# A selective-scan decoder: the three states whose delta\*u\*B GpSimd makes become 4, 8 and 12

## What was changed

The set `POOL_B` is (4, 8, 12) in place of (4, 7, 11), and `DBS_BEHIND`, which says behind which `mul_c` GpSimd makes each product, follows it: each is still made behind `mul_c` of three states earlier. The number of instructions of each kind is the same. States 7 and 11 get a copy of B and a product on VectorE; states 8 and 12 get none, and have their products placed by ScalarE at the end of its steps 7 and 11 where 7 and 11 had theirs at the end of its steps 6 and 10.

```diff
-POOL_B = (4, 7, 11)
+POOL_B = (4, 8, 12)
 VEC_B = [n for n in range(NST) if n not in POOL_B]
 NPB, NVB = len(POOL_B), len(VEC_B)
-DBS_BEHIND = {4: 1, 7: 4, 11: 8}
+DBS_BEHIND = {4: 1, 8: 5, 12: 9}
```

## The computation

```python
xc = silu(conv(xp));  dt, B, C = split(xc @ Wx);  delta = softplus(dt @ Wdt + bdt)
def step(h, inp):                         # 16 states n for each of 256 channels
    u_t, d_t, b_t, c_t = inp
    dA = exp(d_t[:, :, None] * A)
    h = dA * h + (d_t * u_t)[:, :, None] * b_t[:, None, :]
    return h, einsum('bdn,bn->bd', h, c_t)
y = scan(step) + u * Dp
```

## Baseline

| what | before |
|---|---|
| median of 3 runs | 990.9 us (988.42 to 991.39) |
| the profiled execution: time, span | 988.62 us, 986.8 us |
| granted TensorE clock, mean | 0.932 |
| busy: TensorE, VectorE, ScalarE, GpSimd | 833.5, 671.8, 560.9, 487.1 us |
| L1246 scan on VectorE, x320 | 370.5 us, mean 1201 ns |
| L1239 product on VectorE, x260 | 164.9 us, mean 679 ns |
| L957 decay on ScalarE, x320 | 206.9 us, mean 702 ns |
| L967 copy of B on ScalarE, x130 | 76.9 us, mean 592 ns |
| L974 copy of GpSimd's product on ScalarE, x60 | 35.1 us, mean 595 ns |
| L1558 product on GpSimd, x30 | 71.9 us, mean 2397 ns |
| L1551 product with C on GpSimd, x160 | 376.4 us, mean 2359 and 2364 ns |

### Its profile

The page is one execution under the profiler, slowest core; times in us unless marked ns, Lnnn a source line. Parts: engine busy times, 40 slices in busy tenths (PEclk is TensorE's granted clock), DMA queues, the critical chain, the costliest instruction groups (busy, mean ns, idle before and its releaser), DMA issues.

```text
span 986.8 us, 7949 instructions
## 1 busy us (share of the span) xinstructions
PE 833.5 (84%) x2330; PEld 369.7 (37%) x2330; DVE 671.8 (68%) x818; ACT 560.9 (57%) x892; POOL 487.1 (49%) x215
## 2 busy tenths in 40 slices
PE   6488769997999497998979797897978779799997
PEld 2133223444673142333323242333333237444442
DVE  0599996433401789989998999999989746342212
ACT  3787461001235787776878687677866634344444
POOL 1587763000000688978798887988788600000000
PEclk9799879997999798998999899899979999799999
DMA  6455330500000455554545455444454320000000
GB/s 229 141 171 178 112 116 25 206 1 11 1 1 3 165 186 172 161 144 148 177 165 161 151 181 174 158 152 160 142 159 128 109 116 2 1 1 0 1 0 21
DMA packets 52266, 106.77 MB, mean 108 GB/s; under 512 B 6432, under 2 KB 6560, under 8 KB 51456
## 3 DMA queue, kind: packets, MB, share of 16 engines
q1 hardware_dynamic: 51648, 104.23, 32.3%
q10 hardware_dynamic: 576, 2.04, 0.5%
HBM read 105.07 MB, written 1.18 MB: 108 GB/s over the span
## 4 chain that ended last, share of the span: by engine, by line
PE 36%; issue 18%; POOL 16%; DVE 15%; ACT 10%; DMA 4%; SPq 0%; POOLq 0%; DVEq 0%; ACTq 0%
DVE arena L1246 8%; POOL KE_mid L1551 7%; PE bank L789 6%; POOL arena L1551 6%; PE bank L811 6%; DVE bank L1239 3%; PE bank L631 3%; DMA ffw<-stored_rows 3%; PE bank L626 3%; ACT ffw L957 2%; POOL DBS L1558 2%; PE bank L673 2%; PE bank L465 2%; PE bank L847 2%; PE bank L720 1%
## 5 line engine op out<-in xcount | busy, mean ns | idle before, releaser
L1246 DVE TENSOR_TENSOR_SCAN arena<-ffw,bank 128x512 f32<-128x512 f32 x320 | 370.5, 1201 | 22.7 <-ACT bank L974 19.6
L1551 POOL TENSOR_TENSOR arena<-arena,ffw 128x1024 f32<-128x1024 f32 x80 | 188.2, 2359 | 71.9 <-DVE arena L1246 71.7
L957 ACT ACTIVATE ffw<-arena,negA 128x504 f32<-128x504 f32 x320 | 206.9, 702 | 22.5 <-DVE arena L1246 22.3
L1551 POOL TENSOR_TENSOR KE_mid<-arena,ffw 128x1024 f32<-128x1024 f32 x80 | 188.2, 2364 | 43.3 <-DVE arena L1246 43.1
L1239 DVE TENSOR_TENSOR bank<-arena,bank 128x512 f32<-128x512 f32 x260 | 164.9, 679 | 35.3 <-ACT bank L967 35.3
L495 PE MATMUL bank<-KE_mid,const 128*128 128x512 f32 x320 | 155.0, 623 | 26.9 <-POOL KE_mid L1551 26.9
L495 PE MATMUL bank<-arena,const 128*128 128x512 f32 x320 | 159.6, 642 | 21.4 <-POOL arena L1551 21.3
L967 ACT ACTIVATE bank<-ffw 128x512 f32<-128x512 f32 x130 | 76.9, 592 | 74.5 <-DVE bank L1239 37.8
L495 PEld LDWEIGHTS bank<-arena,const 128*128 128x128 f32 x320 | 64.2, 206 | 112.6 <-issue 74.0
L495 PEld LDWEIGHTS bank<-KE_mid,const 128*128 128x128 f32 x320 | 59.8, 196 | 118.1 <-issue 64.1
L465 PE MATMUL bank<-arena,wconv 128*128 128x512 f32 (+3 forms) x160 | 71.5, 599 | 9.9 <-DVE arena L1230 5.0
(11 more groups left out here) (189 smaller groups left out, 966.7 us busy)
## 6 DMA issues: line engine op xcount, KB each, us to landing
ffw<-stored_rows SPq DMA_DIRECT2D x320, 256.0 KB, 3.6
ffw<-in_w SPq DMA_DIRECT2D x4, 2048.0 KB, 11.5
wconv<-in_conv_w SPq DMA_DIRECT2D x5, 512.0 KB, 4.9
late<-in_late SPq DMA_DIRECT2D x10, 256.0 KB, 4.0
early<-in_early ACTq DMA_DIRECT2D x4, 499.0 KB, 5.7
pio<-in_pin SPq DMA_DIRECT2D x1, 1024.0 KB, 10.2
pio<-in_pout SPq DMA_DIRECT2D x1, 1024.0 KB, 12.0
stored_rows<-rows SPq DMA_DIRECT2D x10, 64.0 KB, 2.9
```

The costliest lines, as they stand in the source:

```text
L957: last = A(o, d, ACT.Exp, scale=negA[h][:, c * NST + n:c * NST + n + 1])
L1246: V.tensor_tensor_scan(H[n % H_RING][:, c], DA[:, n % DA_RING, c], DBU[:, c], 0.0, ALU.mult, ALU.add).then_inc(scan_done, 1)
L1551: G_.tensor_tensor(G[n % G_RING], H[n % H_RING], CS[n % ROW_RING].unsqueeze(1).broadcast_to([P, CH, HALF]), ALU.mult).then_inc(g_ready, 1)
```

## Measured

Four runs of the changed kernel took 976.06 to 981.77 us, median 978.49 us, against 991.12 us for the kernel before (four runs).

A forecast was written before the change was run, and what follows sets the result against it. VectorE, busy almost without a gap, was taken to bound the scan stages, so only its idle time could be won. Eight waits at 0.7 us gave 5.6 us, less about 1 us for stage boundaries: 986.0 us, range 981 to 991.5.

The forecast's parts named there:

- VectorE waits for ScalarE's placing, not for GpSimd: Before state 11's scan, VectorE waits for ScalarE to place GpSimd's product: 8 times, 19.6 us in all.
- State 12 has a product and a scan more of VectorE's time: Before state 12's placing, VectorE gets about 3.5 us more work, ScalarE about 1.9 us more.
- State 8 brings a new wait of 0.6 us: Just ahead of the silu block, VectorE waits some 0.6 us for state 8's placing; silu starts about 0.9 us later.
- 0.7 us a stage, eight times, 5.6 us: State 12's scan starts near 653.2 instead of 653.9, 0.7 us won a stage; over eight waits 5.6 us.
- Eight waits: VectorE's waits before state 11's scan, one per stage, counted as 8 and 19.6 us in all.
- About 1 us lost at the stage boundaries: At stage boundaries, where copies already wait for row loads, about 1 us is taken off the gain.
- The slower case that was named: Silu starts later than reckoned; VectorE waits 0.6 us before state 8 and 2.2 before state 12: about 5 us more, 996 us.

## Review

### Why the prediction was right in its mechanism and too small in its size

The main cause of the measured outcome: VectorE, which sets the pace of the scan stages (from the third stage to state 12 of the last it is busy 402.6 of 429.8 us, TensorE 366.0), stood idle for 2.0 to 3.2 us once in nine of the ten stages, before the scan of state 11, until ScalarE placed GpSimd's product. The change cuts that idle time from 22.2 to 11.3 us, and this is most of its gain, 978.5 us against 991.1 us. In eight of the nine stages ScalarE is late there because its program has just gone through four silu and two table loads, 5.1 us; in the last stage, which has no silu block, its program has about 5 us of keys and values there (read from the order of the program; no run took these out). That the place of the hand-over in ScalarE's order is the cause was shown by leaving the states at 4, 7 and 11 and only letting ScalarE place state 11 first in its step, ahead of 2.3 us of other work: the waits fell to 1.7 us and the kernel took 969.6 us against 990.2 us.

The prediction was 986.0 us (981 to 991.5): faster, for this reason, by 5 us. Its steps in turn:

- *VectorE waits for ScalarE's placing, not for GpSimd.* Right. GpSimd's product lay ready 3.5 us before ScalarE took it, and moving only state 11 to 12, with GpSimd's products less evenly spread, gave the whole gain: 974.4 us.
- *State 12 has a product and a scan more of VectorE's time, about 3.5 us, against 1.9 us more work on ScalarE.* Right, and a little too careful: ScalarE came to the placing 11.48 us after the silu block's first table load in place of 9.76, so the work was 1.7 us, and the wait before state 12 is 0.53 or 0.54 us in seven of nine stages, where the sum left 0.8 us.
- *State 8 brings a new wait of 0.6 us, since its placing stands between a decay and the silu block.* Right: 0.63 to 0.78 us. With state 8 moved alone the kernel took 993.9 us, slower by 0.4%. So one half of the change costs time and the other half more than makes up for it.
- *0.7 us a stage, eight times, 5.6 us.* This is the step that failed. It took one stage, with 2.16 us of wait before state 11, for all, and the start of state 12's scan there (653.2 in place of 653.9) for the gain. The waits before were 2.47 us in the mean (22.2 over nine), up to 3.18 us, and what is left after the change is nearly the same everywhere, about 1.2 us in seven of the eight stages with a silu block, since VectorE now waits for ScalarE just ahead of that block and the two go on from there in step. So the stages with the long waits won most: 3.18 - 1.17 = 2.0 us in one, 0.99 us in the stage that was read. The forecast's own numbers already held a better figure. They leave 0.6 us before state 8 and 0.8 us before state 12 (VectorE ready at 648.32 + 0.6 + 3.5 = 652.4, the scan near 653.2), and 19.6 us of waits less eight times 1.4 us is 8.4 us.
- *Eight waits.* There were nine; the ninth, 2.59 us, was booked on GpSimd by the view of waits because an instruction of GpSimd's ended 0.02 us before the scan began. With it the same sum, 22.2 us less nine times 1.4 us, gives 9.6 us, where 10.9 us were measured. One of the nine is in the last stage, which has no silu block, so that the reason given did not hold there; the change brought it from 2.03 to 1.20 us.
- *About 1 us lost at the stage boundaries.* About right: the wait for the decay of a stage's first state grew by 2.2 us, and 0.9 us came back at the output projection. Ahead of the longest of these waits, 1.09 us, ScalarE's copy of B had waited 2.54 us for its row to be loaded, as was supposed.

Part of the miss is not of these steps: the traces of the two kernels differ by 9.7 us, which off the median of 990.9 us would have been 981.2 us, just inside the range. The rest of the 12.6 us between the medians is the spread of single executions: the traced one of the kernel before lay 2.5 us below its median, and 19 later ones took 984.5 to 992.3 us.

The slower case that was named, two waits with the old 2.2 us before the last one, did not come for state 12. It is what happens when only state 7 is moved to 8 and the third state stays at 11: 0.63 and 2.23 us in the same stage, 28.4 us in all, and 993.9 us.

Why the waits before state 11 differed from stage to stage (2.03 to 3.18 us) is read from the traces alone, and no run was made for it: in the eight stages with a silu block ScalarE placed state 11 always 9.76 us after the block's first table load, but began the block later where a copy ahead of it waited for a row load (1.13 us in the stage with 3.18 us) or for TensorE (1.54 us in the one with 3.08 us). Why those row loads came late is open.

### What to carry to other kernels

An engine that is busy 57% of the span, as ScalarE is here, can still hold up the one that sets the pace, once a stage, at the place where its program order puts a hand-over behind a long block; ask where in the order the hand-over stands, not how busy the engine is. When such a wait occurs in every stage, start from the total in the view of waits and subtract what should be left, instead of multiplying the gain of one stage. And before moving work between engines or states, try moving the hand-over in the late engine's own program: here that alone was worth 2.0%, the change of states 1.2%.

### What the runs showed of the hardware

- The silu block's two table loads are half of it, 2.6 of 5.1 us in the kernel before. The Trainium skill, "ScalarE: Activation LUTs", section "What ACT_TABLE_LOAD costs", gives about 1283 ns for a load and with a drain 2.66 us for a switch of sets; the trace agrees on the load (1.28 us) but shows no drain of that size: before the change a silu ends at 643.21 + 0.60 = 643.81, the load starts at 643.83, and the next decay starts at 645.12.

```profile
643.21 0.60 ACT L931 ACTIVATE arena<-bank 128x512 f32<-128x512 f32 x1 [0.21 <-PE bank L471]
643.83 1.28 ACT L897 ACT_TABLE_LOAD   x1
645.12 2.54 ACT L957 ACTIVATE ffw<-arena,negA 128x504 f32<-128x504 f32 x4
```

- Activations of ScalarE that wait for nothing started here at less than their length apart: four silu of 0.59 to 0.62 us started every 0.47 to 0.48 us. With this, and with a wait of 0.21 us for TensorE gone, two more of them lengthened the block by 0.65 us and not by 1.2 us.
- A releaser in the view of waits is inferred from what ended last: a product of GpSimd's that ended at 422.80 got the 2.59 us of a scan that started at 422.82 and, by the program, did not need it.
